# An own probability block by DMA, attention output ahead of k's transposes, and the feed-forward bias as a 129th column

### What is the reference?

```
def attn_layer(x, Wqkv, qs, ksc, Wo):            # 16 heads of 64, windows of 32
    q, k, v = split(x @ Wqkv)
    q = l2norm(q) * qs; k = l2norm(k) * ksc      # then rotary tables on both
    out = local_attention(q, k, v)               # own window and the one before, softmax
    return out @ Wo

def ffn_layer(x, g, bln, W1, b1, W2, b2):
    xn = (x - mu) / jnp.sqrt(var + 1e-05) * g + bln
    a, gate = jnp.split(xn @ W1 + b1, 2, -1)     # 341 columns each, padded to 3 x 128
    return a * gelu(gate) @ W2 + b2

for i in range(6):
    x = attn_layer(shift_tokens(x), ...) + x
    x = ffn_layer(shift_tokens(x), ...) + x
```

### What does the change do?

- Of a tile's four own blocks ScalarE copies three; SyncE's queue moves the fourth, so each tile has four band transfers in place of three.
- TensorE's period: the attention output of slot m-3 comes directly after q's projection, then k's transposes of slot m-1, then the first half of v's projection. The centring product comes before k's projection, the variance right after it and ahead of all scores. q's transposes come before the down projection.
- VectorE: the residual add of the attention comes before the transpose of the probabilities.
- ScalarE: norms, k's copy out, then v's first copy, the centred square, two own blocks, k's squares, the rstd, the third own block, k's norms.
- The six one-column products in period 4l+2 go. `xn` gets a 129th column that holds the norm's bias; in the first tile of a layer the up and gate products are 129 wide, and two additions on VectorE, 3 columns each, make the bias. GpSimd sets the column once a layer.

```diff
-        xn = sb("xn", [P, P])
+        xn = sb("xn", [P, P + 1])
...
+        COPIED = 3
+        MOVED = 16 * (2 * (P // W) - 1 - COPIED)
...
+                    for wd in range(COPIED, P // W):
+                        rows = slice(W * wd, W * wd + W)
+                        sp.dma_start(band[rows, par, wd], probT[rows, par, 1]).then_inc(band_moved[par], 16)
...
 TensorE, up:
-                            mm = pe.matmul(bank[:, P * k:P * k + P], st.up[:, lay(n) % 2, first + k, :], xn[:, :],
+                            mm = pe.matmul(blocks(bank, n)[:, k, :], st.up[:, lay(n) % 2, first + k, :], xn[:, 0:width(n)],
...
 TensorE, period:
                     if head:
                         project_qk(m, 0)
-                        project_v(m, 0)
+                    if tail:
+                        attn_out(m - 3)
                     if scores:
                         turn(m - 1, 1)
+                    if head:
+                        project_v(m, 0)
                     if tail:
-                        attn_out(m - 3)
+                        centred(m - 3)
                     if head:
                         project_qk(m, 1)
                     if tail:
-                        centred(m - 3)
+                        variance(m - 3)
...
-                    if head and m % TILES == 2:
-                        project_bias(lay(m))
                     if live(m - 2):
                         values(m - 2, 0)
+                    if head:
+                        turn(m, 0)
                     if tail:
                         down(m - 3)
-                    if head:
-                        turn(m, 0)
                     if live(m - 2):
                         values(m - 2, 1)
...
 ScalarE, period:
                     if head:
                         squares(m, 0)
-                        v_copy(m, 0)
                         norms(m, 0)
                     if live(m - 1):
                         turned_out(m - 1, 1)
+                    if head:
+                        v_copy(m, 0)
+                    if tail:
+                        centred_square(m - 3)
                     if live(m - 2):
-                        own_bands(m - 2, (0,))
-                        own_bands(m - 2, (1,))
-                        own_bands(m - 2, (2,))
+                        own_bands(m - 2, (0, 1))
                     if head:
                         squares(m, 1)
                     if tail:
-                        centred_square(m - 3)
+                        rstds(m - 3)
                     if live(m - 2):
-                        own_bands(m - 2, (3,))
-                    if tail:
-                        rstds(m - 3)
+                        own_bands(m - 2, (2,))
...
 VectorE:
-                def add_bias(layer):
-                    dve.wait_ge(bias_proj, layer + 1)
-                    wait(dve, hid_done, FF * TILES * (layer - 1))
-                    dve.tensor_tensor(bias[:, layer % 2, :], ps_bias, st.vec[:, layer % 2, 3:], ALU.add).then_inc(bias_done, 1)
+                def gate_bias(n):
+                    dve.wait_ge(gate_done, n + 1)
+                    dve.tensor_tensor(bias[:, lay(n) % 2, FF:], blocks(ps_t, n)[:, :, P], st.vec[:, lay(n) % 2, 3 + FF:],
+                                      ALU.add).then_inc(bias_done, 1)
+
+                def up_bias(n):
+                    dve.wait_ge(a_done, n + 1)
+                    dve.tensor_tensor(bias[:, lay(n) % 2, 0:FF], blocks(ps_q, n)[:, :, P], st.vec[:, lay(n) % 2, 3:3 + FF],
+                                      ALU.add).then_inc(bias_done, 1)
...
+                    if tail:
+                        add_attention(m - 3)
                     if live(m - 2):
                         flip(m - 2)
-                    if tail:
-                        add_attention(m - 3)
...
+                    if tail and (m - 3) % TILES == 0:
+                        gate_bias(m - 3)
                     if head:
                         normalise(m, 1)
+                    if tail and (m - 3) % TILES == 0:
+                        up_bias(m - 3)
                     if tail:
                         hidden(m - 3)
-                    if head and m % TILES == 2:
-                        add_bias(lay(m))
...
 GpSimd:
+                def set_column(n):
+                    pool.wait_ge(st.ff_w[lay(n) % 2], 48 * (lay(n) // 2 + 1))
+                    wait(pool, a_done, n)
+                    pool.tensor_copy(xn[:, P:P + 1], st.vec[:, lay(n) % 2, 1:2]).then_inc(column_set, 1)
```

More of the change, by code:

```diff
@@ L436, in windowed_attention_stack @@
         ps_qk = (ps_q, ps_k)
-        gate, var, small = ps_t[:, 0:FF * P], ps_t[:, 0:P], ps_t[:, FF * P:]
-        a_up = ps_q[:, 0:FF * P]
-        ps_bias = ps_q[:, N:N + 2 * FF]
+        var, small = ps_t[:, 0:P], ps_t[:, FF * P:]
+        width = lambda n: P + (n % TILES == 0)
+        blocks = lambda bank, n: bank[:, 0:FF * width(n)].rearrange("p (k t) -> p k t", t=width(n))
         names = ("qk_proj", "v_proj", "squared", "ssq_done", "norm_ln", "rn_done", "normed", "cosined", "sined", "rotated", "tables",
@@ L446, in windowed_attention_stack @@
                  "var_done", "var_ln", "rstd_done", "xn_done", "gate_done", "a_done", "gelu_done", "hid_done",
-                 "down_done", "x_done", "bias_proj", "bias_done")
+                 "down_done", "x_done", "column_set", "bias_done")
         (qk_proj, v_proj, squared, ssq_done, norm_ln, rn_done, normed, cosined, sined, rotated, tables,
@@ L451, in windowed_attention_stack @@
          var_done, var_ln, rstd_done, xn_done, gate_done, a_done, gelu_done, hid_done,
-         down_done, x_done, bias_proj, bias_done) = map(sem, names)
+         down_done, x_done, column_set, bias_done) = map(sem, names)
         band_moved = [sem(f"band_moved{par}") for par in range(2)]
-        MOVED = 16 * (P // W - 1)
+        COPIED = 3
+        MOVED = 16 * (2 * (P // W) - 1 - COPIED)
         v_prev_moved = [sem(f"v_prev_moved{par}") for par in range(2)]
@@ L564, in turn @@
                     wait(pe, hid_done, FF * (n - 2))
-                    if x == 0:
-                        wait(pe, bias_done, (n + 2) // TILES)
                     for p in range(PAIRS):
@@ L593, in values @@
                     if r == 0:
-                        pe.wait_ge(band_own, P // W * (n + 1))
+                        pe.wait_ge(band_own, COPIED * (n + 1))
                         pe.wait_ge(band_moved[n % 2], MOVED * (n // 2 + 1))
@@ L635, in up @@
                     pe.wait_ge(xn_done, n + 1)
-                    for bank, first, done in ((gate, FF, gate_done), (a_up, 0, a_done)):
-                        if bank is a_up:
+                    if n % TILES == 0:
+                        pe.wait_ge(column_set, lay(n) + 1)
+                    for bank, first, done in ((ps_t, FF, gate_done), (ps_q, 0, a_done)):
+                        if bank is ps_q:
                             pe.wait_ge(normed, 2 * min(n + 3, SLOTS - 1) + 1)
                         for k in range(FF):
-                            mm = pe.matmul(bank[:, P * k:P * k + P], st.up[:, lay(n) % 2, first + k, :], xn[:, :],
+                            mm = pe.matmul(blocks(bank, n)[:, k, :], st.up[:, lay(n) % 2, first + k, :], xn[:, 0:width(n)],
                                            start=(k == 0), stop=True, skip_group_check=True)
                         mm.then_inc(done, 1)
[L645 to L653, removed]
                 def down(n):
                     pe.wait_ge(hid_done, FF * n + FF)
+                    if n % TILES == 0:
+                        pe.wait_ge(bias_done, 2 * lay(n) + 2)
                     for k in range(FF):
@@ L676, in period @@
                         score(m - 1, 2, 3)
-                    if tail:
-                        variance(m - 3)
-                    if scores:
                         score(m - 1, 3, PAIRS)
@@ L772, in gelu @@
                     act.wait_ge(gate_done, n + 1)
-                    act.wait_ge(bias_done, lay(n) + 1)
+                    act.wait_ge(bias_done, 2 * lay(n) + (1 if n % TILES == 0 else 2))
                     wait(act, hid_done, FF * n)
@@ L776, in gelu @@
                         gate_bias = bias[:, lay(n) % 2, FF + k:FF + k + 1]
-                        act.activation(gel[:, k, :], gate[:, P * k:P * k + P], ACT.Gelu, bias=gate_bias).then_inc(gelu_done, 1)
+                        act.activation(gel[:, k, :], blocks(ps_t, n)[:, k, 0:P], ACT.Gelu, bias=gate_bias).then_inc(gelu_done, 1)
                 def period(m):
@@ L866, in flip @@
                     dve.wait_ge(scaled, n + 1)
-                    wait(dve, band_own, P // W * (n - 1))
+                    wait(dve, band_own, COPIED * (n - 1))
                     wait(dve, band_moved[n % 2], MOVED * (n // 2))
@@ L883, in scale_centred @@
                     wait(dve, a_done, n)
-                    dve.scalar_tensor_tensor(out=xn[:, :], in0=small, scalar=st.vec[:, lay(n) % 2, 0:1], in1=rstd[:, :],
```

(12 more changed lines are left out.)

### What does the profiler show before the change?

How to read it: one execution, slowest core, us unless ns; L and a number is a source line. 1 busy time by engine, 2 the same in 40 slices (tenths; PEclk the granted TensorE clock), 3 DMA queues, 4 the chain that set the end, 5 groups by cost and what they waited for, 6 DMA issues and landing times. The chain is left out here.

```text
span 597.7 us, 15671 instructions; the slowest of 8 cores (589.8 to 597.7 us)
## 1 busy us (share of the span) xinstructions
PE 513.0 (86%) x6226; PEld 357.3 (60%) x6250; DVE 433.3 (72%) x665; ACT 420.5 (70%) x732; POOL 369.8 (62%) x256
## 2 busy tenths in 40 slices
PE   4676699999999999999999999999997653888765
PEld 3333366777677777667777766777775542444433
DVE  3554778888788888888788888888895332577833
ACT  3243568888788888888788887888887541466643
POOL 0346898787678868777787776778672106266400
PEclk9777899999999999999999999999999795555677
DMA  5910001321025202251023400220011104000010
GB/s 131 302 56 1 6 20 27 108 57 24 17 59 133 57 23 33 57 144 47 11 64 72 131 23 19 60 57 19 23 29 26 20 3 97 0 1 1 2 39 10
DMA packets 30457, 30.06 MB, mean 50 GB/s; under 512 B 15408, under 2 KB 24112, under 8 KB 29616
## 3 DMA queue, kind: packets, MB, share of 16 engines
q1 hardware_dynamic: 30384, 29.05, 19.0%
HBM read 20.64 MB, written 0.13 MB: 35 GB/s over the span
## 5 line engine op out<-in xcount | busy, mean ns | idle before, releaser
L967 POOL TENSOR_TENSOR wa_qks<-wa_qkn,wa_tab_s 128x512 f32<-128x512 f32 x96 | 147.9, 1562 | 64.3 <-DVE wa_qkn L833 64.2
L973 POOL TENSOR_TENSOR wa_qkc<-wa_qkc,wa_qks 128x1024 f32<-128x1024 f32 x48 | 113.2, 2358 | 32.8 <-DVE wa_qkc L842 28.9
L827 DVE TENSOR_REDUCE wa_ssq<-wa_sq 128x16 f32<-128x1024 f32 x48 | 58.5, 1219 | 27.8 <-ACT wa_sq L711 26.9
L743 ACT ACTIVATE wa_band<-wa_probT 32x512 f32<-32x512 f32 x96 | 60.2, 627 | 8.9 <-DVE wa_probT L871 6.4
L842 DVE TENSOR_TENSOR wa_qkc<-wa_qkn,wa_tab_c 128x1024 f32<-128x1024 f32 x48 | 63.5, 1322 | 1.5
L546 PE MATMUL wa_ps_k<-st_qkv,XS 128*128 128x512 f32 x96 | 48.9, 633 | 8.6 <-ACT wa_kT L730 8.6
L977 POOL TENSOR_TENSOR wa_prob<-wa_prob,wa_srec 128x1024 f32<-128x1024 f32 x24 | 45.7, 1905 | 12.7 <-DVE wa_srec L862 11.9
L604 PE MATMUL wa_ps_vo<-wa_band,wa_v_sb 128*64 128x128 f32 x768 | 53.4, 281 | 0.0
L546 PE MATMUL wa_ps_q<-st_qkv,XS 128*128 128x512 f32 x96 | 51.1, 658 | 2.5 <-ACT wa_qT L726 1.6
L557 PE MATMUL wa_ps_vo<-st_qkv,XS 128*128 128x512 f32 x96 | 52.6, 631 | 0.0
L622 PE MATMUL wa_ps_t<-wa_o_sb,st_o 128*128 128x128 f32 x384 | 47.0, 276 | 1.4 <-ACT wa_o_sb L749 1.4
(11 more groups left out here) (196 smaller groups left out, 1110.5 us busy)
## 6 DMA issues: line engine op xcount, KB each, us to landing
st_qkv<-in_w_qkv SPq DMA_DIRECT2D x6, 1024.0 KB, 7.8
wa_band<-wa_probT SPq DMA_DIRECT2D x72, 64.0 KB, 2.0
st_qkv<-in_w_qkv SPq DMA_DIRECT2D x6, 512.0 KB, 5.9
st_o<-in_w_o SPq DMA_DIRECT2D x6, 512.0 KB, 5.2
st_up<-in_w_up SPq DMA_DIRECT2D x6, 384.0 KB, 7.7
wa_v_prev<-wa_v_sb SPq DMA_DIRECT2D x72, 32.0 KB, 1.9
st_down<-in_w_down SPq DMA_DIRECT2D x6, 192.0 KB, 7.3
wa_diag<-wa_probT SPq DMA_DIRECT2D x72, 16.0 KB, 1.9
```

Of the source, the lines that this page charges most:

```text
L743: act.activation(band[rows, n % 2, wd], probT[rows, n % 2, 1], ACT.Copy).then_inc(band_own, 1)
L827: dve.tensor_reduce(ssq[:, x, :], sq[:, x], AX.X, ALU.add).then_inc(ssq_done, 1)
L967: last = pool.tensor_tensor(qks[:, x, :, to], qkn[:, x, :, src], table, ALU.mult)
L973: pool.tensor_tensor(qkc[:, x], qkc[:, x], qks[:, x], ALU.add).then_inc(rotated, 1)
```

### How fast was the old version?

| what | value |
|---|---|
| time, median of 3 | 598.99 us (597.88 to 614.15) |
| the profiled execution | 599.54 us, span of its slowest core 597.7 us |
| spans of the 8 cores | 589.8 to 597.7 us |
| PE, DVE, ACT, POOL busy, share of the span | 86%, 72%, 70%, 62% |
| the same in 120 to 440 us, inside the stack, of 320 us | 313.25, 272.47, 271.14, 243.88 us |
| granted clock in 120 to 440 us | 1.00 |
| one own-block copy on ScalarE | 627 ns, x96 |
| one of SyncE's band transfers | 590 ns to issue, 2.0 us to land (median), x72 |

### Faster or slower?

The kernel needs nearly the same time, 0.38% less.

The kernel after takes 596.12 us (median of 16 executions), the kernel before 598.0 us on the same chips: a ratio of 0.9962, 95% interval 0.9945 to 0.9979. That is 2.3 us faster, where 8.5 us was forecast. The ratio compares only executions in which both dies kept their clock, 13 of 16 of either kernel. The profiled execution took 596.3 us, with cores between 586.9 and 594.5 us.

What follows compares the result with a forecast made beforehand. The prediction took the stack's 24 overlapped slots as one loop through all engines, with TensorE nearly full; 599 us less 4.5 for the bias and 4 for the reordering gave 590.5 us, range 582 to 600.

Steps and rivals of the forecast that it cites:

- The fourth transfer: SyncE's queue in each tile: the added band transfer lands well before the values need it; no time booked for it.
- The copy taken from ScalarE: ScalarE in each tile: dropping one own-block copy frees 0.63 us a tile, mostly off the path; no gain booked.
- The bias: Period with the six one-column products: 1.07 us longer than an ordinary one; 0.75 us a layer saved, times 6, about 4.5 us.
- The products' 1.07 us: Period holding the six one-column products: 18.24 us against an ordinary 17.17 us, the excess counted as what their removal saves.
- the new additions: VectorE: two small additions, with a column in the first tile's products, estimated to cost 0.3 us a layer.
- The reordering: Small waits in the stack's periods: net gain of 0.2 us a period over about 20 periods, 4 us.
- the earlier exponential: Softmax sum's 0.83 us wait a period for an exponential behind q's copies: q's transposes moved earlier shorten it.
- the later down projection: TensorE: down projection comes about 0.9 us later behind q's transposes; VectorE's last add and k's cosines wait for it.
- The strongest way to the other side: Later down projection delays k's cosines through the transpose by 0.6 us or more in 24 periods: +14 us, ending at 609 us.

### Why was the prediction wrong?

The forecast was 590.5 us, 582 to 600: right in the direction, inside the range, and nearly four times too large in the change (8.5 us forecast, 2.3 us measured). The main cause of the measured outcome is the probability block that went from ScalarE's copies to SyncE's queue, which the forecast put at nothing on both sides. With neither a copy nor a transfer for that block, which then stays zero, the kernel took 0.9874 of the kernel before, 7.5 us less. With the transfer it took 0.9962: the transfer, issued ahead of the `diag` transfers in the same queue, takes 5.3 us back, more than half. With the fourth copy on ScalarE instead it took 1.0078: the copy would have taken back 12.2 us. So the change is a sum of three: order and column, with all four copies on ScalarE, cost 4.7 us; the copy that ScalarE no longer makes gives 12.2 us; the transfer in its place costs 5.3 us. (Each is a difference of two ratios times 598 us, and the two that use the 0.9874 are known to some 3 us.) That 7.5 us without the transfer lie near the forecast 8.5 us is luck, as they come from other terms.

1. **The fourth transfer was taken to be free.** The prediction said that it lands well before the values need it. It does: TensorE never waits for a band transfer in the kernel after. What was not asked is what stands behind it. Each transfer of this queue takes about 0.6 us to issue, and the four `diag` transfers come next. TensorE's waits for them rose from 0.15 to 3.0 us a core, the longest 2.5 us in the first period of the drain (the time from the last slot's normalisation of q to the stack's last store). With the fourth transfer taken away and nothing put in its place the waits were 1.6 us and the time 0.9874 instead of 0.9962, with a core's stack 4.0 us shorter by the profiles (1.5 in the periods, 2.5 in the drain). That the transfer costs this is shown; its path is shown for the 1.4 us of waits and open for the rest, in which the clock has a part (point 6). With one transfer more, 14 to 16 waits a core appeared, 13.2 us in all, and the kernel took 607.24 us. This is the step that failed, and point 2 is its other half.

2. **The copy taken from ScalarE was called mostly off the path.** In the new order it is on it. With the fourth copy put back on ScalarE, right behind the third, three of the four kinds of period grew by 0.63 to 0.65 us and the fourth by 0.46 for a copy of 0.63 us, and the kernel took 604.21 us, 1.0078 of the kernel before. The copies stand ahead of k's norms, the table load, v's copy and the gelu, with no idle time between, and TensorE and VectorE wait at the end of the row. So without the freed copy the reordering would have been a loss: the transfer is what makes it pay, and costs part of it again.

3. **The bias was mis-sized: 0.75 us a layer and 4.5 us in all by the forecast.** With the six one-column products back in the new order the kernel took 0.998 in place of 0.9962, about 1 us and not clear of the noise; by the periods the column gives 0.35 us a layer there. In the old order it gives 0.25 us a layer, and the column alone took 0.999 of the time before. Two readings fell. The products' 1.07 us were taken to be theirs in any order, but in the new one they fill a wait of 0.71 us for v's copy: the long period is 17.45 us with them and 17.21 without, where the kernel before has 18.10. And the 0.3 us for the new additions, which rested on no row, depend on the order. In the old one they cost 0.5 us in the first tile's period, since VectorE waits 0.31 us for the gate products and 0.20 us for its own addition. In the new one VectorE waits 0.49 us (median) for the gelu at that point in the other periods; in the first tile's 0.21 us are left of this wait, and that period grows by only 0.08 us (17.09 to 17.17).

4. **The reordering, 0.2 us a period by the forecast.** Everything but the column, so the new order with the moved block, gave 0.54 us a layer, 0.14 us a period, and 0.998 in time. The size looks nearly right, but the freed copy is in it, as point 2 shows, and the reason fell. The prediction had the earlier exponential against the later down projection with something left over. The sum's wait of 0.8 us went and a wait of 0.8 us for the down projection came. With the down projection put first again the two swapped back, a layer took 68.41 us in place of 68.60, and the kernel took 0.9906 in place of 0.9962: q's transposes ahead of the down projection, of which the forecast hoped for a gain, cost 3.3 us.

5. **The strongest way to the other side** was the later down projection at 0.6 us a period with nothing given back, 609 us. The delay is real, 0.80 us in the timeline, but most of it is given back by the sum's wait, and point 4 has what is left.

6. **Between the stack and the end.** The mean core gained 4.0 us by the two profiles (594.0 to 590.0), the slowest one 3.2 us (597.7 to 594.5), and the time by the repeated executions 2.3 us. The drain is 1.6 us longer, and the granted clock differs there. In 459 to 464 us it is 0.50, the lower of the two levels (1.2 GHz), on cores 1 and 3 of the kernel after, and 1.00 (2.4 GHz) on cores 2 and 4:

```profile
core 1: us, PE busy (x) PEld busy (x) DVE busy (x) ACT busy (x) POOL busy (x), PEclk, DMA share, GB/s
459.00:464.00 5.00, 4.61 (x30) 3.69 (x30) 2.17 (x4) 1.84 (x3) 0.31 (x1) 0.50 0.10 26
...
core 2: us, PE busy (x) PEld busy (x) DVE busy (x) ACT busy (x) POOL busy (x), PEclk, DMA share, GB/s
459.00:464.00 5.00, 4.08 (x43) 3.57 (x44) 2.17 (x4) 2.14 (x3) 1.10 (x1) 1.00 0.10 26
```

Five of the eight cores have such a stretch at the lower level, which begins 24 to 27 us into the drain, inside the wait for `diag` or up to 2 us behind it; they drained in 53.4 to 56.3 us, the other three in 51.5 to 52.1. Without the fourth transfer three cores have it (52.7 to 53.1 us) and five have not (49.9 to 50.8); in the kernel before no core has it at that place. But the three undisturbed cores of the kernel after had waited 1.7 to 2.5 us as well, so what lets the clock of one core fall and not of another stays open. The Trainium skill, "TensorE: Matmul & The Clock Gate", section "What's actually happening", states that a monitor gates the clock by how busy the engine has been; a wait ahead of a lower clock on five of eight cores is in line with it and does not prove it.

Three things stay open. The fourth transfer behind the `diag` ones, or in another engine's queue, was not tried; with two blocks moved, when the band's last transfer came 0.6 us later, TensorE already waited 1.8 us a core for the band, so a much later one would cost too. The waits that are left without the fourth transfer, 1.6 us a core, come from the new order in a way that was not isolated. And the new order with both of its losses taken out, the fourth transfer and the late down projection, was not run.

### What carries over to other kernels?

When a transfer is added to a queue, do not only ask when it lands: ask what is issued behind it and how much time that had to spare. When work is taken off an engine "off the path", ask again in the new order, by looking for a row of instructions with no idle time between them; and a small instruction's cost (0.5 or 0.1 us here) is set by the idle time at the place where it goes, not by its length alone. Where a wait vanishes after a reordering, look for one of the same size on another line before a gain is booked. When a change has several parts, run it with each one put back: here the total of 2.3 us hid terms of 12.2, 5.3 and 4.7 us.

### What did the runs show of the hardware?

- The issue of the four `diag` transfers of 16 KB each, 2.58 us in the median of the kernel before and 3.0 us in that of the kernel after, took 3.87 us in the drain of core 0. A single one ran up to 1.97 us (median 0.61 us) on core 4 of the kernel with two moved blocks, and from issue to landing 1.9 us in the median and up to 4.2 us. The Trainium skill, "DMA: Bandwidth & Descriptors", section "Anatomy of one DMA — SWDGE (gpsimd) path", puts the fixed part of a transfer that GpSimd issues at about 2.0 us. The 1.9 us here, issued by SyncE, lie close to it.
- 128 or 129 columns made no difference that the trace shows: the three up products of one half (six records) took 0.83 us in either form.
- The stack's drain varied between 51.5 and 56.3 us among the cores of one execution, with granted clocks of 0.62 to 1.00 in the same 10 us (455 to 465). The slowest core sets the time.
